# Cross stage of a decoder block: masks of three of eight shifted score units done by GpSimd on the exponentials

### Which function is being tuned?

```python
def _L0_xattn_ref(mask, encodings, w_in, b_in, w_out, b_out, w_ct, b_ct, local_size):   # local_size = 64
    N, E, T, H = (8, 128, 512, 8)
    n, e, t = mask.shape
    d = e // H
    x = jnp.transpose(mask, (0, 2, 1))
    qkv = x @ w_in.T + b_in
    ...
    scores = jnp.einsum('bqhd,bkhd->bhqk', q, k) / jnp.sqrt(jnp.asarray(d, q.dtype))
    idx = jnp.arange(t)
    band = jnp.abs(idx[:, None] - idx[None, :]) <= local_size
    neg = jnp.asarray(jnp.finfo(scores.dtype).min, scores.dtype)
    scores = jnp.where(band[None, None], scores, neg)
    attn = jax.nn.softmax(scores, axis=-1)
    o = jnp.einsum('bhqk,bkhd->bqhd', attn, v).reshape(n, t, e)
    ...
x = x + _L0_xattn_ref(_layernorm(x, axis=-1), ctx_2048, ..., 64)
```

### What does the change do?

For the units of slots 1, 2 and 3 the shifted scores are written without masks (`start=cut`), and GpSimd multiplies the outer thirds of their exponentials, taken as 32-bit integers, by 0 or 1 (`cap`), in place. `cap` is made once by VectorE at the start of the stage. TensorE's products with the values wait for the three GpSimd operations of that batch as well. The copies of the values move one slot later: from slots 4 and 5 to slots 5 and 6, the second behind the remainder of the query.

```diff
+CUT = (1, 2, 3)
...
+        cap = sb("cap", [P, 4, 2, TS], I32)
...
-            def unit(S, rows, s, still, moving):
+            def unit(S, rows, s, still, moving, cut=False):
 
                 p, hf = divmod(s, 2)
-                for j in range(2):
+                for j in range(0 if cut else 2):
...
                                            still[0:rows, h, tile * TS:(tile + 1) * TS], moving[0:rows, h, lo:hi],
-                                           start=False, stop=True, skip_group_check=True)
+                                           start=cut, stop=True, skip_group_check=True)
...
-                unit(Se, SHIFTED, s, K[b % 3], Q[b % 3]).then_inc(se_full, 1)
+                unit(Se, SHIFTED, s, K[b % 3], Q[b % 3], s in CUT).then_inc(se_full, 1)
...
                     wait(pe, v_ready, b + 1)
+                    wait(pe, ex_cut, len(CUT) * (b + 1))
...
+            def outside_cut(b, s):
+                p, hf = divmod(s, 2)
+                wait(pool, ex_ready, SLOTS * b + s + 1)
+                sides = ex[:, (PAIRS * b + p) % RING, 4 * hf * WIN:4 * (hf + 1) * WIN].bitcast(I32).rearrange("p (j w c) -> p j w c", j=4, w=3)[:, :, 0:3:2, :]
+                pool.tensor_tensor(sides, sides, cap[:, :, :, :], ALU.mult).then_inc(ex_cut, 1)
+
             def step(b):
                 if real(b):
                     maxima_low(b, 1)
                 if real(b + 2):
                     low(kp, kr, b + 2, k_mid, k_low)
+                if real(b):
+                    for s in CUT:
+                        outside_cut(b, s)
                 if b == -1:
+                    wait(pool, cap_ready, 4)
                     wait(pool, k_low, b + 3)
...
                 if b == -3:
+                    for j in range(4):
+                        dve.tensor_scalar(cap[:, j, :, :], t["band"][:, 4 * TS:6 * TS].rearrange("p (w c) -> p w c", w=2), -0.5 * BIG, None,
+                                          ALU.is_gt).then_inc(cap_ready, 1)
                     normalised(0)
...
                         maxima_rest(b + 1, 0)
                         if real(b + 3):
                             normalised(b + 3)
+                    if s == 5 and real(b + 1):
                         head_values(b + 1, 0)
-                    if s == 5 and real(b + 1):
-                        head_values(b + 1, 1)
                     if s == 6 and real(b + 3):
                         rest(qp, qr, 0, b + 3, q_high, q_low, q_rest)
+                    if s == 6 and real(b + 1):
+                        head_values(b + 1, 1)
```

More of the change, by code:

```diff
@@ L9 @@
 BF16 = mybir.dt.bfloat16
+I32 = mybir.dt.int32
 ALU = mybir.AluOpType
@@ L998, in cross @@
         w_rounded, w_whole, k_ones = sem("w_rounded"), sem("w_whole"), sem("k_ones")
+        cap_ready, ex_cut = sem("cap_ready"), sem("ex_cut")
         block = ctx.enter_context(nc.Block())
```

### What does the profiler show before the change?

The page is one execution under the profiler, slowest core; times in us unless marked ns, Lnnn a source line. Parts: engine busy times, 40 slices in busy tenths (PEclk is TensorE's granted clock), DMA queues, the critical chain, the costliest instruction groups (busy, mean ns, idle before and its releaser), DMA issues. The chain is left out here.

```text
span 1159.6 us, 25175 instructions
## 1 busy us (share of the span) xinstructions
PE 1031.3 (89%) x9604; PEld 774.1 (67%) x9604; DVE 788.0 (68%) x1440; ACT 665.4 (57%) x1204; POOL 601.7 (52%) x584
## 2 busy tenths in 40 slices
PE   6688999999999999999965489999999995389996
PEld 5567878888888888888853256667676762144443
DVE  6577767666666566667743377787877664499995
ACT  5645555445445454555652158676777664288885
POOL 3664657656567565766652523444535333355453
PEclk9899999999999999999986699999999996699999
DMA  9143544333243233232561768787877710000000
GB/s 345 45 164 127 215 155 151 116 143 133 86 148 145 74 145 110 109 146 103 218 218 25 163 159 179 190 185 175 184 186 150 156 40 20 34 19 29 37 29 37
DMA packets 51144, 147.67 MB, mean 127 GB/s; under 512 B 10448, under 2 KB 24272, under 8 KB 39760
## 3 DMA queue, kind: packets, MB, share of 16 engines
q1 hardware_dynamic: 42288, 86.93, 28.2%
q0 software_dynamic: 8064, 58.72, 13.7%
q10 hardware_dynamic: 672, 0.40, 0.1%
HBM read 120.46 MB, written 25.17 MB: 126 GB/s over the span
## 5 line engine op out<-in xcount | busy, mean ns | idle before, releaser
L1292 DVE TENSOR_REDUCE mx<-Sm 128x4 f32<-128x768 f32 x128 | 122.5, 957 | 83.5 <-PE Sm L1033 81.3
L282 PE MATMUL Qb<-a_xTh,WqH 128*128 128x256 f32 x512 | 147.4, 288 | 1.1 <-DVE a_vl L800 0.8
L283 PE MATMUL Qb<-a_xTl,WqH 128*128 128x256 f32 x512 | 146.6, 286 | 0.0
L284 PE MATMUL Qb<-a_xTh,WqL 128*128 128x256 f32 x512 | 146.4, 286 | 0.0
L627 POOL TENSOR_TENSOR a_pr<-a_pr_plain,a_ph 128x512 fp32r<-128x512 f32 x64 | 83.4, 1304 | 110.9 <-ACT a_ph L447 110.8
L740 DVE TENSOR_TENSOR a_turned<-Qb,sinS 64x512 f32<-64x512 f32 (+1 forms) x144 | 94.9, 659 | 65.4 <-PE Qb L284 47.9
L1131 ACT ACTIVATE x_ex<-Se 128x768 f32<-128x768 f32 x128 | 103.8, 811 | 59.7 <-PE Se L1033 59.6
L459 ACT ACTIVATE Lb<-Lb 128x512 f32<-128x512 f32 x64 | 37.2, 582 | 173.6 <-PE Ob L354 173.6
L609 POOL TENSOR_TENSOR a_ql<-a_rot,a_qh 128x512 fp32r<-128x512 f32 x64 | 84.1, 1319 | 100.0 <-ACT a_qh L467 99.9
L367 PE MATMUL Yb<-a_WoH,a_oH 128*128 128x512 f32 x256 | 103.9, 406 | 4.3 <-POOL a_oN L605 4.3
L282 PEld LDWEIGHTS Qb<-a_xTh,WqH 128*128 128x128 f32 x512 | 99.9, 195 | 4.9 <-DVE a_vl L800 1.9
(11 more groups left out here) (200 smaller groups left out, 2791.0 us busy)
## 6 DMA issues: line engine op xcount, KB each, us to landing
a_WoH<-wo_parts POOLq DMA_DIRECT2D x28, 1024.0 KB, 5.1
a_WoL<-wo_parts POOLq DMA_DIRECT2D x28, 1024.0 KB, 7.1
K<-k_parts SPq DMA_DIRECT2D x32, 256.0 KB, 7.6
q_parts<-x_qp SPq DMA_DIRECT2D x16, 384.0 KB, 2.9
k_parts<-x_kp SPq DMA_DIRECT2D x16, 384.0 KB, 3.4
Q<-q_parts SPq DMA_DIRECT2D x16, 384.0 KB, 5.3
a_w_stage<-in_gateT SPq DMA_DIRECT2D x8, 704.0 KB, 4.2
x_w_stage<-in_gateT SPq DMA_DIRECT2D x8, 704.0 KB, 5.2
```

What stands on the lines that cost most here:

```text
L282: pe.matmul(out, w_hi(k), xTh[:, k, :], start=(k == 0), stop=False)
L283: pe.matmul(out, w_hi(k), xTl[:, k, :], start=False, stop=False)
L284: mm = pe.matmul(out, w_lo(k), xTh[:, k, :], start=False, stop=(k == KD - 1))
L1292: dve.tensor_reduce(mx[:, half, at:at + 4].rearrange("p (j a) -> p j a", j=2), Sm[:, :, 0:2 * WIN].rearrange("p j (a c) -> p j a c", a=2), ...
```

### What were the times without the change?

| what | value |
|---|---|
| time, median of 3 (lowest to highest) | 1161.15 us (1159.72 to 1161.8) |
| the profiled execution's own time | 1161.45 us |
| its span | 1159.6 us |
| busy over the span: TensorE, VectorE, ScalarE, GpSimd | 1031.3, 788.0, 665.4, 601.7 us |
| busy in 700 to 980 us: TensorE, VectorE, ScalarE, GpSimd | 265.10, 203.13, 193.10, 123.13 us |

### What was predicted before the run?

The prediction took TensorE as the limit in the cross stage. From 1161.15 us it took 10.6 for masks, added 1.6 for losses in the steps and 0.8 for preparing caps: 1153 us, range 1148.5 to 1160.

### Faster or slower?

About level: a run takes 0.43% less time than it did.

| what | before | after |
|---|---|---|
| median (lowest to highest) of 20 executions | 1160.84 us (1158.94 to 1164.68) | 1155.72 us (1152.85 to 1160.11) |
| ratio, 95% interval | | 0.9957 (0.9946 to 0.9968) |
| profiled execution: own time, span | 1161.45, 1159.6 us | 1154.38, 1152.6 us |

What follows compares the result with a forecast made beforehand.

Steps and rivals of the forecast that it cites:

- The main cause of the gain: Cross stage: TensorE was taken as the limit, busy 18.71 of the 18.90 us of one step of one batch.
- 0.66 us of masks a step: TensorE, cross stage: one unit's mask costs about 0.22 us, and three are removed in each step, 0.66 us saved.
- 0.1 us given back: Each cross step: 0.1 us taken as lost to GpSimd holding up VectorE and to slots 3 to 5 not giving all.
- the prediction doubted it for slot 3: Slots 3 to 5 won't give their full share, as TensorE starts slot 5's masks right behind VectorE's maxima.
- Sixteen such steps, 10.6 us: TensorE, cross stage: three masks of about 0.22 us removed in each of 16 steps, 10.6 us saved in all.
- 1.6 and 0.8: Losses in the cross stage: 1.6 us at 0.1 us a step, and 0.8 us once for preparing the caps.
- a product of integers at the price of one of floats: GpSimd: each 128x512 integer product assumed to cost a float one's 1.27 us, 3.8 us a step, taking GpSimd to 12.4 us.
- The rival, a product of 3 us: GpSimd: integer products of about 3 us delay normalising and maxima every step, some 1180 us; chance of slower 0.12.
- The hold-up between GpSimd and VectorE: Gate product right after third mask product can hold up VectorE: normalising took 1.33 us beside a GpSimd operation, 0.53 otherwise.
- Caps: Start of the cross stage: four small VectorE operations before the first normalisation, about 0.2 us each, 0.8 us once.

### Why was the prediction right in its direction and its range, and too high in the gain?

The forecast was 1153 us, in a range of 1148.5 to 1160; 1155.7 us was measured against 1160.8, a gain of 5.1 us where 8.2 were forecast.

**The main cause of the gain.** The prediction took TensorE for the limit, and for a full step of the cross stage that held: busy 18.71 of 18.90 us. Without the mask matmuls of three units an undisturbed step takes 18.30 instead of 18.91 us, and TensorE is still busy 18.08 us of it. Leaving the masks out and putting nothing in their place, with the copies where they had been, gave 18.25 us a step and 1153.1 us in all (ratio 0.9925, 0.9903 to 0.9946). GpSimd's products added to the kernel before, with all masks kept, gave 1163.0 us (1.0017, 1.0000 to 1.0034). So the removed TensorE work makes the gain, not the new place of the work or the order of the copies.

**Step by step: 0.66 us of masks a step, less 0.1 us given back.** An undisturbed step became 0.61 us shorter, where 0.56 were forecast. In the steps laid side by side the three slots without masks are 0.22 us shorter each, the full price of a unit's masks (the prediction doubted it for slot 3), and slot 4 is 0.10 us longer.

**Sixteen such steps, 10.6 us.** This step of the prediction failed: it multiplied by all 16 steps what holds in the full ones. Leaving the masks out and nothing else gained 7.3 us by the medians and 8.7 by the ratio, where 10.6 were counted; its interval, 6.3 to 11.3 us, does not exclude them, but the stretches of the profiles show where they are missing. What GpSimd's work, the caps and the moved copies then cost, 2.2 us by the medians and 3.7 by the ratios, is near the 2.4 us (1.6 and 0.8) put down for it, though the cross stage of the profiled executions shows no such price (349.6 us without masks and products, 348.9 in the changed kernel). In the profiled executions of the changed kernel and the one before, steps 2 to 12 gained 4.2 us where eleven full ones would have gained 6.7; steps 13 and 14 gained 0.5 instead of 1.2 us; steps 0 and 1 lost 0.4 us. The end of the stage, from batch 15 on, gained 1.8 us: 0.66 are its own three masks, and 0.42 come from the clock, which fell to its lower level one slot later (1.66 instead of 2.08 us for that slot); the other 0.7 come behind the last exponentials. This end varies by itself: it took 34.5 to 35.1 us in three kernels with all masks and 32.7 to 34.4 in five without. The sum, with the start of the stage, is 5.3 us. Two things take the missing part:

- In steps 0 and 1 TensorE is not the limit. VectorE's maxima end the waits in slots 2 and 3 of step 0: 0.44 and 1.42 us instead of 0.21 and 1.03. The clock falls behind the second, and the two slots take 6.75 instead of 4.99 us. Of this only 0.4 us are left after two steps, since the kernel before waited 1.76 us for key rows at the start of step 1, and the changed one doesn't. With the masks of batch 0 put back the two slots took 4.99 us again, but in the execution that was profiled the next unit waited 2.15 us for its key rows and the clock fell there. The time (1155.8 us, ratio 0.9949, 0.9930 to 0.9968) can't be told from that of the changed kernel, nor from one that is 1 us faster.
- In the middle a shorter step has used up the slack of transfers. In its profile the kernel before never waits for key rows there; the changed one waits 0.55 and 0.77 us in two steps, and the one without masks and products 3.0 us in all. With eight of the twelve weight loads of the stage left out, these waits are gone and steps 2 to 12 take 202.2 instead of 203.8 us, while the kernel before is not helped (208.3 and 208.1 us). Eleven undisturbed steps would take 201.3 us. In the whole time the loads were worth 1.8 us, which the spread of the executions does not separate from nothing. The rest are delays of up to 0.5 us within groups of matmuls, for which the profile shows no releaser; what they wait for stays open.

These parts are read from one profiled execution of each kernel. The changed kernel's 20 executions spread over 7.3 us, and its profiled one is 1.3 us below their median; which of the waits grow in the slower ones was not seen.

**GpSimd: a product of integers at the price of one of floats.** The estimate was 1.27 us each. The operation took 1.27 us where nothing stood beside it and up to 1.83 us otherwise, 1.41 us in the mean; GpSimd's work in a step became 12.94 us, where 12.4 were estimated. So the products were some 10% dearer than forecast, on an engine that has room. The rival, a product of 3 us that would have brought the time to 1180 us, did not come.

**The hold-up between GpSimd and VectorE.** The prediction said that the gate product, now right behind the third mask product, could hold up VectorE's normalising. It came as said: beside the gate product normalising took 0.83 to 1.13 us instead of 0.53. In the changed kernel, the one with the products alone and the one with the copies put back it ended 0.27 to 0.29 us behind the gate product in all 33 cases, however long before that end it had started. So it was held until GpSimd's operation was over; the 1.33 us at the start of the stage, from which the prediction took its hold-up, ended in the same way 0.28 us behind an operation of GpSimd. The Trainium skill, GPSIMD Engine Reference, section Key points, says that GpSimd shares its SBUF interfaces with VectorE, and that it contends with VectorE's instructions in a 2-port perf mode or with two SBUF inputs. The held operation has one tensor as its input; the trace fits the sentence if it runs in a 2-port mode, but does not name the mode. The price hangs on the copy that stood behind it: with the products added to the kernel before, copies in place, a step took 19.10 instead of 18.91 us (ratio 1.0017, 1.0000 to 1.0034), and the changed kernel with its copies put back took 18.65 instead of 18.30 us a step (ratio 0.9964, 0.9951 to 0.9978). The move of the copies thus pays for the products in the full steps. In the whole time the move was worth 1.2 us by the medians, within the measurement.

**Caps.** The four small operations of VectorE that prepare the caps, forecast at 0.8 us, took 0.63 us in all and start the first normalisation 0.55 us later; the first exponentials came 0.75 us later in the stage.

### What carries over to other kernels?

Work taken off the limiting engine is worth its length only in the steps where that engine is the limit: count the filling and the draining steps apart, and look in each for what would wait next. A step that gets shorter also shortens the time that its transfers have; a stream that showed no wait before may show some after. When a second engine takes over work, look for what runs beside it and what stands right behind that: moving the copies one slot on was worth 0.35 us in an undisturbed step, and only 1.2 us, within the measurement, in the whole time.

### What did the runs show of the hardware that was not expected?

- Less work made TensorE slower. In slots 2 and 3 of step 0, with waits of 0.44 and 1.42 us instead of 0.21 and 1.03 around shorter work, the granted clock fell to its lower level for some 3.6 us, a group of eight matmuls took 2.04 instead of 1.16 us, and the two slots 6.75 instead of 4.99 us. All four kernels without masks in that step showed it (6.70 to 6.75 us), none of the four with them (4.99 to 5.00 us). The length of a wait alone does not tell: the clock fell behind the wait of 1.42 us, and stayed up in step 1 behind waits of 1.76 and 2.06 us for key rows in the kernel before, with and without the weight loads.
- VectorE's normalising of 128x512 f32, 0.53 us by itself, was not slowed beside GpSimd's gate product but held until its end: in all 33 cases of three profiles it ended 0.27 to 0.29 us behind it, and so took 0.83 to 1.13 us.
- An integer product of 128x512 on GpSimd, in place and over two outer thirds of each window, takes the same 1.27 us as a float product of that size where nothing holds it up, and 1.41 us in the mean of 48.
